# Another order for the weight preparation in the first 11 chunks of a transformer-like kernel

### Which function is being tuned?

```python
def ffn(input, SU_ug, SU_dp, Wscale_ug, Wscale_dp, W_up, W_gate, W_down):   # INTER 1024, SCALE 64
    x = input.reshape(-1, 256)
    x = fwht(x * SU_ug) / SCALE               # normalized Walsh-Hadamard transform
    x_up = x @ W_up.T * (Wscale_ug[:INTER] * SCALE)
    x_gate = x @ W_gate.T * (Wscale_ug[INTER:] * SCALE)
    x = silu(x_gate) * x_up
    x = fwht(x * SU_dp) / SCALE
    return x @ W_down.T * (Wscale_dp * SCALE)

x = x + 0.5 * ffn(layernorm(x), ...)
x = x + attn(layernorm(x), ...)     # attn: x @ (Wr + Wc) + bias, two triangular decay matrices
x = x + 0.5 * ffn(layernorm(x), ...)
```

### What does the change do?

The low half of the first input group is transposed before the first fold instead of after it. The transposes of weight groups 1, 2 and 3 and the folds of 1, 2 and 3 move to chunks 1 to 3, a fold of group K directly ahead of the transposes of group K + 1. The exchange of the maxima, the down-weight transposes and folds and their copies come one chunk later. The scaling of the down weights on VectorE moves from before chunk 0 into chunk 1, one last-stage butterfly moves from VectorE to GpSimd, and on VectorE the low part of weight group 0 comes ahead of the row maxima of group 1.

```diff
--- before.py
+++ after.py
@@ -212,7 +212,6 @@
         wd_scaled = sem("wd_scaled")
         wd_sq = sem("wd_sq")
         wd_bfl = sem("wd_bfl")
-        wd_bfl_v = sem("wd_bfl_v")
         wd_T = sem("wd_T")
         wdT_ready = sem("wdT_ready")
         wd_fold = sem("wd_fold")
@@ -359,8 +358,9 @@
                 pool.wait_ge(wd_bfl, 2 * b + 2)
                 pool.wait_ge(wd_sq, b + 1)
                 wd_butterfly(pool, 1, b, wd_bfl)
-            pool.wait_ge(wd_bfl, 6)
-            wd_butterfly(pool, 2, 0, wd_bfl)
+            for b in range(2):
+                pool.wait_ge(wd_bfl, 2 * b + 6)
+                wd_butterfly(pool, 2, b, wd_bfl)
 
             pool.wait_ge(consts, 4)
             pool.wait_ge(mxg_ready, 1)
@@ -456,8 +456,7 @@
             def wd_transposes(r):
 
                 if r == 0:
-                    pe.wait_ge(wd_bfl, 10)
-                    pe.wait_ge(wd_bfl_v, 2)
+                    pe.wait_ge(wd_bfl, 12)
                 if r == 1:
                     pe.wait_ge(mxg_ready, 1)
                 if r >= 2:
@@ -480,28 +479,22 @@
             def prepare_within(K):
 
                 if K == 1:
-                    w_folds(1)
-                if K == 3:
-                    w_transposes(3)
+                    w_transposes(1)
+
+            def prepare(K):
+
+                if 1 <= K < 4:
+                    w_folds(K)
+                if 1 <= K < 3:
+                    w_transposes(K + 1)
                 if K == 4:
-                    w_folds(3)
-
-            def prepare(K):
-
-                if K == 0:
-                    w_transposes(1)
-                if K == 1:
-                    w_transposes(2)
-                if K == 2:
-                    w_folds(2)
-                if K == 3:
                     mx_transpose()
-                if K == 4:
+                if K == 5:
                     mx_broadcast()
-                if 5 <= K < 9:
-                    wd_transposes(K - 5)
                 if 6 <= K < 10:
-                    wd_folds(K - 6)
+                    wd_transposes(K - 6)
+                if 7 <= K < 11:
+                    wd_folds(K - 7)
 
             BY_KB = [(kb, w, h) for kb in range(KB) for w, h in ((HI, HI), (HI, LO), (LO, HI))]
             HI_FIRST = sorted(BY_KB, key=lambda step: step[1])
@@ -557,8 +550,8 @@
             warm_up(5)
             w_transposes(0)
             x_transposes(HI)
+            x_transposes(LO)
             w_folds(0)
-            x_transposes(LO)
             pe.wait_ge(cols_ready, 1)
             for K in range(NJ * NC):
                 j, c = divmod(K, NC)
@@ -654,20 +647,19 @@
 
                 if K == 0:
                     wT_copy(2)
+                if K == 1:
                     scale_rows(3)
-                if K == 1:
-                    wd_square(0)
-                    wd_square(1)
                 if K == 2:
                     w_hi(2)
+                    wT_copy(3)
+                    wd_square(0)
                 if K == 3:
-                    wT_copy(3)
-                if K == 4:
                     w_hi(3)
+                    wd_square(1)
+                if 7 <= K < 11:
+                    wd_hi(K - 7)
                 if 6 <= K < 10:
-                    wd_hi(K - 6)
-                if 5 <= K < 9:
-                    wdT_copy(K - 5)
+                    wdT_copy(K - 6)
 
             sc.wait_ge(consts, 1)
             sc.activation(warm[:, :], mhalf[:, 0:1], ACT.Silu)
@@ -677,8 +669,8 @@
             xT0_copy(LO)
             w_hi(0)
             scale_rows(1)
+            scale_rows(2)
             wT_copy(1)
-            scale_rows(2)
             sc.wait_ge(mx_ready, 1)
 
             for K in range(NJ * NC):
@@ -818,9 +810,9 @@
             chained(dve.reciprocal(suinv[:, :], sumx[:, :]))
             dve.wait_ge(cols_ready, 1)
             dve.tensor_scalar(sk[:, :], cols[:, C_SUG], suinv[:, 0:1], WS, ALU.mult, ALU.mult).then_inc(sk_ready, 1)
-            row_max(1)
             dve.wait_ge(sk_ready, 1)
             w_lo(0)
+            row_max(1)
             row_max(2)
             row_max(3)
 
@@ -841,8 +833,6 @@
             chained(dve.tensor_scalar(beta[:, :], asgi[:, :], LO_UP * F16_TOP / PS_TOP / PS_TOP, None, ALU.mult),
                     dve.tensor_tensor(fch[:, :], fch[:, :], cols[:, C_SUD], ALU.mult))
             dve.tensor_reduce(mx[:, 0:1], fch[:, :], AX_X, ALU.max, apply_absolute_value=True).then_inc(mx_ready, 1)
-            wd_scale(0)
-            wd_scale(1)
 
             def feta_scales():
 
@@ -860,23 +850,25 @@
 
                 if K == 0:
                     w_lo(1)
+                if K == 1:
+                    wd_scale(0)
+                    wd_scale(1)
                 if K == 2:
                     w_lo(2)
+                if K == 3:
+                    w_lo(3)
                     dve.wait_ge(wd_sq, 2)
                     dve.tensor_reduce(mx[:, 1:2], wdss[:, :], AX_X, ALU.max).then_inc(mx_ready, 1)
-                if K == 3:
+                if K == 4:
                     dve.wait_ge(mx_T, 1)
                     chained(dve.tensor_reduce(m2[:, :], T[0][0:2, 0:P], AX_X, ALU.max))
                     dve.tensor_scalar(m2d[:, :], ident[0:2, 0:2], m2[:, 0:1], None, ALU.mult).then_inc(m2d_ready, 1)
-                if K == 4:
-                    w_lo(3)
+                if K == 5:
                     feta_scales()
-                    dve.wait_ge(wd_bfl, 8)
-                    wd_butterfly(dve, 2, 1, wd_bfl_v)
-                if 6 <= K < 10:
+                if 7 <= K < 11:
                     dve.wait_ge(feta_ready, 1)
-                    wd_lo(K - 6)
-                if K == 9:
+                    wd_lo(K - 7)
+                if K == 10:
                     dve.wait_ge(wdhi_ready, NC)
                     dve.tensor_scalar(wdn[:, :, HI_DN, :], wdn[:, :, HI, :], 1.0 / LO_UP, None, ALU.mult)\
                        .then_inc(wdlo_ready, 1)
```

### What does the profiler show before the change?

One profiled execution on the slowest core, in us unless ns is written; L12 is line 12 of the kernel. 1 busy time (PEld: TensorE's weight loads), 2 busy tenths in 40 slices (PEclk: granted clock), 3 DMA queues, 4 the chain that ended last, 5 costly groups with the idle time before them and its releaser, 6 DMA issues.

```text
span 547.5 us, 8211 instructions
## 1 busy us (share of the span) xinstructions
PE 530.9 (97%) x3198; PEld 319.4 (58%) x3198; DVE 369.3 (67%) x671; ACT 233.1 (43%) x401; POOL 131.9 (24%) x156
## 2 busy tenths in 40 slices
PE   7877999999999999999999999999999999999997
PEld 5333455656565656565656666565656565656576
DVE  8666673636797969655797964679795478753432
ACT  3484553433536362533536343453634344343320
POOL 3556510103414143102425110341411043100000
PEclk9798899999999999999999999999999999999999
DMA  7800202020301101010201102030202112030102
GB/s 266 312 0 1 40 1 39 2 38 1 40 0 20 21 12 27 1 38 2 40 0 20 20 0 40 1 78 1 63 15 59 21 38 40 1 77 1 40 1 78
DMA packets 38702, 20.46 MB, mean 37 GB/s; under 512 B 32492, under 2 KB 35336, under 8 KB 38664
## 3 DMA queue, kind: packets, MB, share of 16 engines
q1 hardware_dynamic: 38664, 19.94, 14.2%
HBM read 7.88 MB, written 4.19 MB: 22 GB/s over the span
## 4 chain that ended last, share of the span: by engine, by line
PE 93%; DVE 4%; ACT 2%; issue 1%; POOL 0%; DVEq 0%; POOLq 0%; ACTq 0%
PE Dn L532 29%; PE G L518 21%; PE U L518 21%; PE T L518 18%; PE U L550 1%; PE G L550 1%; PE Dn L428 1%; PE Dn L478 1%; PE T L428 1%; DVE a L888 0%; DVE wug L745 0%; ACT xn L636 0%; PE T L467 0%; ACT wug L627 0%; DVE act L894 0%
## 5 line engine op out<-in xcount | busy, mean ns | idle before, releaser
L532 PE MATMUL Dn<-wdn,act 128*128 128x256 f16 x1440 | 176.3, 273 | 0.0
L701 ACT ACTIVATE act<-a 128x512 f16<-128x512 f32 x128 | 80.7, 630 | 203.2 <-DVE a L888 203.2
L532 PEld LDWEIGHTS Dn<-wdn,act 128*128 128x128 f16 x1440 | 140.9, 98 | 41.2
L518 PE MATMUL G<-xT,wug 128*128 128x512 f16 x534 | 132.6, 385 | 2.4 <-ACT wug L627 2.4
L888 DVE SCALAR_TENSOR_TENSOR a<-U,beta,sil 128x512 f32<-128x512 f32 x89 | 66.3, 744 | 100.4 <-PE U L518 73.2
L518 PE MATMUL U<-xT,wug 128*128 128x512 f16 x534 | 131.5, 383 | 0.0
L518 PE MATMUL T<-xT,wug 128*128 128x512 f16 x468 | 107.4, 379 | 0.0
L894 DVE SCALAR_TENSOR_TENSOR act<-act,a 128x512 f16<-128x512 f16 x128 | 102.3, 799 | 0.1
L518 PEld LDWEIGHTS U<-xT,wug 128*128 128x128 f16 x534 | 52.7, 99 | 65.0 <-issue 3.8
L693 ACT ACTIVATE sil<-G,sug 128x512 f32<-128x512 f32 x89 | 60.6, 680 | 52.3 <-PE G L518 52.3
L518 PEld LDWEIGHTS G<-xT,wug 128*128 128x128 f16 x534 | 52.4, 99 | 50.8 <-issue 7.8
(11 more groups left out here) (120 smaller groups left out, 274.7 us busy)
## 6 DMA issues: line engine op xcount, KB each, us to landing
xs<-in_L_attn_x_dram SPq DMA_DIRECT2D x7, 512.0 KB, 10.8
out_dram<-xs SPq DMA_DIRECT2D x14, 256.0 KB, 2.0
wn<-in_L_ffn_W_up_dram SPq DMA_DIRECT2D x4, 256.0 KB, 4.8
wn<-in_L_ffn_W_gate_dram SPq DMA_DIRECT2D x4, 256.0 KB, 5.0
wds<-in_L_ffn_W_down_dram SPq DMA_DIRECT2D x2, 512.0 KB, 6.8
xs<-in_L_attn_x_dram SPq DMA_DIRECT2D x2, 256.0 KB, 3.0
out_dram<-xs SPq DMA_DIRECT2D x4, 128.0 KB, 1.9
xT<-xhl SPq DMA_TRANSPOSE x30, 3.0
```

The lines of the kernel that those rows point to most:

```text
L518: mm = pe.matmul(banks[bank_of(K)][:, :], wug[:, kind, w, kb, c * P:(c + 1) * P], xT[:, fs, h, :, kb, :], start=(n == 0), stop=(n == 5))
L532: mm = pe.matmul(Dn[t // 2][:, (t % 2) * D:(t % 2 + 1) * D], act[:, K % RING, a, t * P:(t + 1) * P], wdn[:, c, w, :], start=(c == 0 and t ...
L701: sc.activation(act[:, K % RING, HI, :], a32[:, K % NB, :], ACT.Copy, scale=1.0 / LO_UP)\
```

### What were the times without the change?

| what | before |
|---|---|
| median of 3 runs | 548.57 us |
| profiled execution, its own time | 549.05 us |
| its span in the profile | 547.5 us |
| TensorE busy, share of the span | 530.9 us, 97% |
| VectorE, ScalarE, GpSimd busy | 369.3, 233.1, 131.9 us |
| mean granted clock of TensorE | 0.988 |
| TensorE busy in 0 to 110 us | 96.43 us |
| TensorE busy in 35 to 55 us | 12.60 us |
| the eight low-half transposes on TensorE | 0.87 us |
| first down product (chunk 11) starts | 76.17 us |

### What was expected?

TensorE, busy 97% of the span, was taken to bound the kernel. Savings of 2.4 us at the head, 2.4 in middle waits and 0.5 of slow stretch, written as about 5.2, off 548.57 gave 543.4 us, range 540.8 to 547.0.

### What happened to the run time?

Change in run time: -1.2%.

The kernel after the change takes 543.08 us (median of 4 runs, 543.05 to 543.15) against 549.09 us before in the same comparison (4 runs, 548.29 to 551.48): ratio 0.9884, 95% interval 0.9852 to 0.9915. The profiled execution's span went from 547.5 to 541.5 us, and the first down product, from which on TensorE is full in both kernels, starts at 70.19 instead of 76.17 us. The difference of 5.98 us is that of the spans: all of the gain is made in the first 76 us.

A forecast was written before the change was run, and what follows sets the result against it.

The forecast's parts named there:

- Where it happens: Start of the kernel: the change acts only there, and what it takes off carries through to the end one for one.
- The head: Before the first gate product: low-half transposes move into TensorE's 1.93 us gap, so that product starts about 2.4 us earlier.
- The middle waits: TensorE's idle time for the maximum and the last down-weight butterfly: 5.0 us in place of 7.4, 2.4 saved.
- The waits where copies on ScalarE hold the folds: Middle, where copies and folds now chase each other: 1 us of TensorE waiting expected.
- the broadcast: Middle, at the broadcast of the maximum: 1 us of TensorE waiting expected.
- the maximum: Middle, asked for one chunk later but with ScalarE's squares later too: some 2 us of TensorE waiting expected.
- the last wait: Ahead of the first down product, whose preparation ends one chunk later: 1 us of TensorE waiting expected.
- The slow clock: Slow stretches behind the two middle idles: about half of one such stretch saved, 0.4 to 0.6 us.
- GpSimd: Behind the second square: seven or eight butterflies of 1.38 us on GpSimd, ending just in time, near 49.5 us.

### Why was the prediction right, and where its steps were not?

The time was right: 543.4 us was said, with 540.8 to 547.0, and 543.08 us measured. The sum was 2.4 us at the head, 2.4 us of waits in the middle and 0.5 us of slow clock (5.3 us; it was written as 5.2). The traces have 3.60 us at the head, 0.54 us of waits and 1.84 us less busy time in the middle, 5.98 us. All three terms were mis-sized, two too small and one too large; that the total came out is in good part luck.

- **Where it happens.** That the change acts only on the start and carries through one for one was right: the first down product came 5.98 us earlier, and the profiled span was 6.0 us shorter.
- **The head.** It was said that moving the low-half transposes into TensorE's wait ahead of the first fold makes the first gate product start 2.4 us earlier, at 16.6 us. It started 3.60 us earlier, at 15.45 us. The mechanism was right, and this edit alone took the kernel from 548.79 to 544.16 us, 4.6 us of gain. The size was short because the fold was taken over at its 3.15 us; it took 1.95 us once TensorE was busy in the wait ahead of it.
- **The middle waits.** It was said that 7.4 us of waiting would become 5.0. It became 6.86 us, in five pieces (0.94, 1.77, 0.95, 2.50, 0.70 us): this step failed. The waits where copies on ScalarE hold the folds were put at 1 us and measured 2.71, the broadcast at 1 and measured 2.50; the maximum was put at 2 and measured 0.95, and the last wait, ahead of the first down product, was put at 1 and measured 0.70.
- **The slow clock.** The half-speed stretches were priced at 0.5 us of gain. This was the largest miss, and the half-speed stretches behind the two waits at the head were not in the price at all. Before, half speed cost 1.2 us in the first fold (3.15 against 1.95 us) and 1.7 us in chunk 0 (5.15 us from its gate products to the next ones, against 3.46 us at full clock). It cost 1.2 us in the gate products of chunk 4 (2.69 against 1.45 us) and 1.7 us in chunk 6 (5.57 us to the next gate products, against 3.89 us). After, only chunk 6 is slow, by 1.7 us. From the first gate product to the first down product that is 2.9 us less at half speed, yet busy time fell by 1.84 us only. About 1 us of busy time at full clock thus came with the new order; where it lies is not shown. Filling the waits of the kernel before with dummy matmuls, real work unmoved, brought 548.79 down to 543.72 us: 5.1 us was the price of the clock alone.
- **GpSimd.** Seven or eight of its butterflies were expected behind ScalarE's second sum of squares of the down weights, ending near 49.5 us, just in time; there were six, slower ones, and they ended at 50.11 us. At the slow chunk 6 that cost TensorE no wait. With the waits filled and chunk 6 fast TensorE waited 0.85 us for them, and the time stayed at 543.09 us.

The main cause of the measured gain is the low-half transposes moved ahead of the first fold: 4.6 us with that line alone. Only 1.8 us of it is a shorter path (543.72 to 541.92 us with all waits filled); the other 2.8 us is TensorE no longer running at half speed in the first fold and in chunk 0. The rest of the change, folds paired with transposes and the down weights one chunk later, adds about 1.1 us at the median (544.16 to 543.08 us); without the head edit it brought 1.9 us (548.79 to 546.93 us). It gains only through the clock, for which two waits of 3.5 to 3.9 us became five of 2.5 us and less. With the clock held full the same reordering is 1.2 us slower (541.92 against 543.09 us), and in the traces it waits for the down weights. Behind the last dummy matmuls TensorE waits 0.85 us for GpSimd's last butterfly, 0.58 us for a copy of ScalarE and 0.70 us ahead of the first down product for VectorE's last piece. In the old order it waits 0.63 us for VectorE's butterfly and then runs without a pause to the first down product. The second wait goes back to VectorE, which copied the broadcast maximum at 50.63 us, 4.3 us after TensorE's broadcast (46.29 us).

How firm this is: the head edit alone had one run in four at 542.88 us, below every run of the full change, so the 1.1 us of the middle rests on medians and on the two traces (first down product at 71.50 and 70.19 us), of which the first is of the slowest of the four, 544.36 us. The 1.8 us and the 2.8 us are differences between runs of two comparisons, in which the kernel before had 548.79 and 548.73 us. With the head edit and its waits filled one run in four took 543.27 us (clock 0.997), so the 1.2 us holds for the other three. Which of the middle's edits costs the 1.2 us, the later exchange of the maxima, the down weights one chunk later or the butterfly moved from VectorE to GpSimd, was not tried.

The Trainium skill, page "TensorE: Matmul & The Clock Gate", section "Part 1: The HAM clock gate", says of the clock that "the default state is throttled, and activity releases the throttle". The filled waits agree: dummy activity alone kept the clock at 1.00 and took 5.1 us off. The Trainium skill, page "GPSIMD Engine Reference", section "4.1 Engine selection", puts GpSimd at about half of VectorE's speed for element-wise work on two inputs. The trace of the kernel before agrees: two such butterflies took 1.29 us on VectorE, 0.65 us each, and six took 8.29 us on GpSimd, 1.38 us each.

```profile
52.30 1.29 DVE L254 TENSOR_TENSOR wds<-wds 128x512 f32<-128x512 f32 x2
```

### What carries over to other kernels?

A wait of TensorE can have two prices, the wait itself and the half-speed work behind it, and most of what a reordering gains can be the second (2.8 of the 4.6 us here). Dummy matmuls in the wait measure it without moving any work. Independent TensorE work belongs in such a wait first. When a reordering wins, repeat it with the waits filled: here that showed that the new order in the middle was a loss of 1.2 us, which the clock had hidden, and that one moved line with filled waits (541.92 us in three of four runs) beats the whole change (543.08 us). Then follow the chain back: the engine with the slowest step need not be on it.

### What did the hardware show unexpectedly?

- The same wait does not always lower the clock. Behind a wait of 1.93 us the first fold took 3.15 us at half speed in one execution and 1.95 us at full speed behind 1.92 us in another, of the same order up to there. The kernel before spread from 547.07 to 552.22 us over the two sets of runs of the experiments, roughly in steps of its mean granted clock (0.991 near 547.1, 0.988 near 548.7, 0.984 near 549.8, 0.981 near 551.6 us), while the same kernel with its waits filled stayed within 543.71 to 543.81 us in four runs.
- A slow clock can be free: the kernel after ran chunk 6 at half speed, 1.7 us longer, and with the clock held full it took 543.09 instead of 543.08 us. Without dummy matmuls, too, one of its runs had a clock of 1.00 and took 543.15 us. The other engines had only then finished what came next: the first down-weight fold started at 54.43 us behind the slow chunk and at 54.48 us behind the fast one.
- GpSimd's butterflies were slower in the new place with no change in their shape: 1.50 us at the median, 1.27 us at the shortest and 2.24 us at the longest of twelve. VectorE was busier at the same time, 7.32 against 5.95 us between 40 and 50 us; that this is the reason was not tested. VectorE's step `act` (128x512 in f16) took 1.37, 1.11 and 1.75 us at 37.7, 43.9 and 48.9 us, while butterflies ran, and 0.68 to 0.69 us at all its other places in the first 80 us; one of those (32.4 us) fell beside butterflies too.
